# Adjacency loads cut by source nodes, and a gather that begins every result tile from the first half

**Profile.** How to read it: one execution, slowest core, us unless ns; L and a number is a source line. 1 busy time by engine, 2 the same in 40 slices (tenths; PEclk the granted TensorE clock), 3 DMA queues, 4 the chain that set the end, 5 groups by cost and what they waited for, 6 DMA issues and landing times.

```text
span 123.5 us, 2479 instructions; the slowest of 8 cores (122.9 to 123.5 us)
## 1 busy us (share of the span) xinstructions
PE 117.5 (95%) x905; PEld 107.4 (87%) x905; DVE 80.4 (65%) x340; ACT 62.1 (50%) x117; POOL 20.2 (16%) x41
## 2 busy tenths in 40 slices
PE   5989979999999999999999999999999999999990
PEld 2358979989999999999999899999998999889990
DVE  0785797799965788396457769397478432544652
ACT  4031262468673788058674689355844625651010
POOL 5332022661320300024320000021030000000000
PEclk9999999999999999999999999999999999999999
DMA  3999999910000000000000000000000010000002
GB/s 119 169 244 306 289 364 327 334 80 0 5 0 0 3 5 0 0 3 0 5 0 0 0 0 5 0 0 0 0 0 8 0 42 0 9 34 5 0 0 85
DMA packets 4571, 7.53 MB, mean 61 GB/s; under 512 B 464, under 2 KB 3792, under 8 KB 4304
## 3 DMA queue, kind: packets, MB, share of 16 engines
q1 hardware_dynamic: 4272, 7.12, 19.1%
q10 hardware_dynamic: 288, 0.26, 0.6%
HBM read 6.86 MB, written 0.52 MB: 60 GB/s over the span
## 4 chain that ended last, share of the span: by engine, by line
PE 77%; DVE 9%; DMA 6%; POOL 2%; issue 1%; SPq 1%; DVEq 0%
PE wide_a L451 12%; PE wide_b L451 10%; PE up L330 9%; PE up L332 9%; PE up L331 9%; DMA adj_a<-in_adj 6%; PE wide_a L435 5%; PE wide_b L435 5%; PE wide_b L495 3%; PE wide_a L495 3%; PE up L424 3%; POOL rstd_a L276 2%; DVE xs_b L1109 2%; PE wide_a L373 2%; DVE xn_a L960 1%; PE wide_b L373 1%
## 5 line engine op out<-in xcount | busy, mean ns | idle before, releaser
L787 ACT ACTIVATE hid<-up,later 128x256 f32<-128x256 f32 (+1 forms) x64 | 37.0, 582 | 33.8 <-PE up L332 22.5
L451 PEld LDWEIGHTS wide_a<-raw_dn,hid 128*128 128x128 f32 x128 | 16.0, 191 | 0.8
L451 PE MATMUL wide_a<-raw_dn,hid 128*128 128x128 f32 x128 | 16.2, 275 | 0.0
L1109 DVE SCALAR_TENSOR_TENSOR xs_b<-wide_b,wsel_b,xs_b 128x128 f32<-128x128 f32 x30 | 8.5, 344 | 10.7 <-PE wide_b L451 10.7
L451 PEld LDWEIGHTS wide_b<-raw_dn,hid 128*128 128x128 f32 x120 | 14.6, 192 | 0.6
L451 PE MATMUL wide_b<-raw_dn,hid 128*128 128x128 f32 x120 | 14.7, 275 | 0.0
L276 POOL TENSOR_TENSOR rstd_a<-var_a,half 128x2 f32<-128x2 f32 x8 | 6.4, 797 | 31.1 <-DVE var_a L947 31.1
L1109 DVE SCALAR_TENSOR_TENSOR xs_a<-wide_a,wsel_a,xs_a 128x128 f32<-128x128 f32 x32 | 9.1, 344 | 3.3 <-PE wide_a L451 3.3
L276 POOL TENSOR_TENSOR rstd_b<-var_b,half 128x2 f32<-128x2 f32 x8 | 6.0, 753 | 27.5 <-DVE var_b L947 27.4
L435 PE MATMUL wide_b<-raw_0dn,hid 128*128 128x128 f32 x64 | 9.4, 276 | 0.0
L435 PE MATMUL wide_a<-raw_0dn,hid 128*128 128x128 f32 x64 | 9.3, 276 | 0.0
(11 more groups left out here) (229 smaller groups left out, 250.7 us busy)
## 6 DMA issues: line engine op xcount, KB each, us to landing
adj_a<-in_adj SPq DMA_DIRECT2D x2, 512.0 KB, 8.3
adj_b<-in_adj SPq DMA_DIRECT2D x2, 512.0 KB, 10.4
raw_up<-in_w1up SPq DMA_DIRECT2D x1, 1024.0 KB, 14.0
raw_dn<-in_w1dn SPq DMA_DIRECT2D x1, 1024.0 KB, 15.7
raw_0up<-in_w0up SPq DMA_DIRECT2D x1, 512.0 KB, 9.3
raw_0dn<-in_w0dn SPq DMA_DIRECT2D x1, 512.0 KB, 11.3
later<-in_later SPq DMA_DIRECT2D x1, 471.0 KB, 11.3
consts<-in_consts SPq DMA_DIRECT2D x1, 288.0 KB, 8.7
```

The lines of the kernel that those rows point to most:

```text
L451: return mm(summed_in(g, u // PER_E1, t), hid[:, n % HELD, at], raw_dn[:, u * D:(u + 1) * D], start=start, stop=stop, skip_group_check=True)
L787: act(hid[:, n % HELD, at], up[n % 2][:, at], func, bias=col(bias, u, u + 1)).then_inc(hid_ok, 1)
L1109: last = v.scalar_tensor_tensor(xs[g][:, t], summed_in(g, e, t), wsel[g][:, t, e:e + 1], xs[g][:, t], ALU.mult, ALU.add)
```

**Timings so far.**

| what | value |
|---|---|
| median of 3 runs | 125.73 us (125.25 to 126.62) |
| profiled execution, its time | 125.4 us |
| its span, slowest core | 123.5 us |
| spans of the eight cores | 122.9 to 123.5 us |
| TensorE busy | 117.5 us (95%) |
| VectorE busy | 80.4 us (65%) |
| ScalarE busy | 62.1 us (50%) |
| GpSimd busy | 20.2 us (16%) |
| DMA bytes | 7.53 MB, nearly all of it in the first 25 us |

**Task.**

```python
# x: 16 graphs x 512 nodes x 128 features; adj: 16 x 512 x 512; all f32
def reference(x, adj, nodemask, ...):
    x = x + gnn0(layernorm(x), adj)     # relu([x, (adj @ x) / rowsum(adj)] @ weight + bias)
    x = x + ffn0(layernorm(x))          # 32 experts of width 32, the best one of each node, relu
    x = x + gnn1(layernorm(x), adj, nodemask)   # h = x @ W.T + b; att = sigmoid(s1 + s2 + b) * adj * masks
                                        # att / rowsum(att) @ h
    x = x + ffn1(layernorm(x))          # 8 experts of width 256, the best two, exact gelu
    return x
```

**Modification.** There are three parts. The adjacency halves are cut by source nodes (blocks `k`), so each partition's piece of a half is one row of 4 KB in place of four rows of 1 KB. `gather0` becomes two functions: `gather0_first` adds the two first source blocks into all four result tiles, and `gather0_rest` adds the two last into two of them and reports them. The number of products is the same. The x of graph B is loaded by one transfer in place of two. With this come new program orders for TensorE, ScalarE, VectorE and, in one place, GpSimd.

```diff
         def load_adj(eng, g, h):
-            at = slice(h * HN, (h + 1) * HN)
-            load(eng, adj[g][:, :, at], adj_d[g][:, :, at], adj_in[h][g])
+            at = slice(h * HT, (h + 1) * HT)
+            load(eng, adj[g][:, at], adj_d[g][:, at], adj_in[h][g])
...
             load_x(eng, A, 1)
-            load_x(eng, B, 0)
-            load_x(eng, B, 1)
+            load(eng, xs[B][:, :, :], x_d[B], x_in[0][B])
             load_adj(eng, A, 0)
...
-            def gather0(g, h):
+            def gathered(g, t, k):
+                return mm(tiles[g][:, t, 0:D + 1], adj[g][:, k, t * P:(t + 1) * P], vals[g][:, k, :],
+                          start=(k == 0 and t % HT == 0), stop=(k == NT - 1), skip_group_check=True)
+
+            def gather0_first(g):
 
                 need("pool_set", pool_set, POOL_SET)
                 need(f"ysb_ok{g}", ysb_ok[g], HALVES)
-                eng.wait_ge(adj_in[h][g], 16)
+                eng.wait_ge(adj_in[0][g], 16)
+                for t in range(NT):
+                    for k in range(HT):
+                        gathered(g, t, k)
+
+            def gather0_rest(g, h):
+
+                need(f"adj_in1{g}", adj_in[1][g], 16)
                 for t in range(h * HT, (h + 1) * HT):
-                    for k in range(NT):
-                        last = mm(tiles[g][:, t, 0:D + 1], adj[g][:, k, t * P:(t + 1) * P], vals[g][:, k, :],
-                                  start=(k == 0 and t % HT == 0), stop=(k == NT - 1), skip_group_check=True)
+                    for k in range(HT, NT):
+                        last = gathered(g, t, k)
                 last.then_inc(agg0_ps[g], 1)
...
# TensorE's order
             project_own(A)
-            gather0(A, 0)
+            gather0_first(A)
+            gather0_rest(A, 0)
             turn(0, B, 0)
             turn(0, B, 1)
-            gather0(A, 1)
+            gather0_rest(A, 1)
             project0(B, 0)
+            project0(B, 1)
             project_own(B)
-            project0(B, 1)
+            gather0_first(B)
             turn(1, A, 0)
-            gather0(B, 0)
+            gather0_rest(B, 0)
             route0(A, 0)
+            gather0_rest(B, 1)
+            up_products(1)
+            up_products(0)
+            turn_choice0(A, 0)
             turn(1, A, 1)
-            gather0(B, 1)
-            turn_choice0(A, 0)
-            up_products(0)
-            up_products(1)
             take_out(0)
...
# ScalarE's order
             neighbours(A, 1)
+            up0_rounded(0)
             whole(0, B, 0)
...
# VectorE's order
             normed(0, A, 0)
+            normed(0, A, 1)
             layer_stats(0, B, 0)
-            normed(0, A, 1)
+            layer_stats(0, B, 1)
             normed(0, B, 0)
-            layer_stats(0, B, 1)
             own(A)
             normed(0, B, 1)
             aggregated(A, 0)
             layer_stats(1, A, 0)
+            up0_rest(0)
+            normed(1, A, 0)
             aggregated(A, 1)
-            normed(1, A, 0)
             layer_stats(1, A, 1)
-            up0_rest(0)
-            normed(1, A, 1)
             lo(1, A, 0)
             best_one(A, 0)
+            normed(1, A, 1)
...
```

More of the change, by code:

```diff
@@ L552, in _ @@
             up_products(3)
-            turn_choice0(A, 1)
+            down0(1)
             take_out(3)
-            down0(1)
             up_products(4)
+            down0(2)
             take_out(4)
             up_products(5)
+            down0(3)
             take_out(5)
-            down0(2)
             up_products(6)
             take_out(6)
+            down0(4)
             up_products(7)
-            down0(3)
+            down0(5)
+            turn_choice0(A, 1)
             take_out(7)
@@ L566, in _ @@
             up_products(8)
-            down0(4)
+            down0(6)
+            turn(1, B, 0)
             take_out(8)
             up_products(9)
-            down0(5)
+            down0(7)
             take_out(9)
             up_products(10)
-            down0(6)
             take_out(10)
+            down0(8)
             up_products(11)
-            down0(7)
+            route0(B, 0)
             take_out(11)
             up_products(12)
+            down0(9)
             take_out(12)
-            down0(8)
@@ L581, in _ @@
-            turn(1, B, 0)
             up_products(13)
+            down0(10)
+            take_out(13)
+            down0(11)
             up_products(14)
-            take_out(13)
-            route0(B, 0)
+            down0(12)
+            turn_choice0(B, 0)
             take_out(14)
-            down0(9)
             up_products(15)
-            down0(10)
+            down0(13)
             take_out(15)
-            down0(11)
-            down0(12)
-            down0(13)
+            turn(1, B, 1)
@@ L594, in _ @@
+            up_products(16)
             down0(14)
             down0(15)
[L596 to L599, removed]
             take_out(16)
             up_products(17)
-            project1(A, 0)
[L603 to L607, removed]
+            route0(B, 1)
+            take_out(17)
+            turn(2, A, 0)
+            up_products(18)
@@ L608, in _ @@
+            down0(16)
+            take_out(18)
+            up_products(19)
+            down0(17)
+            take_out(19)
+            project1(A, 0)
             turn(2, A, 1)
-            up_products(19)
             up_products(20)
-            take_out(19)
+            take_out(20)
+            up_products(21)
             project1(A, 1)
             turn_choice0(B, 1)
-            take_out(20)
-            down0(17)
+            take_out(21)
+            down0(18)
             first_score(A)
-            up_products(21)
@@ L618, in _ @@
-            down0(18)
-            take_out(21)
+            up_products(22)
+            up_products(23)
             down0(19)
-            up_products(22)
+            take_out(22)
             down0(20)
-            take_out(22)
+            down0(21)
             gather1(A, 0)
@@ L659, in _ @@
             down0(30)
+            up_products(32)
             down0(31)
+            route1(A)
             up_products(33)
+            turn(2, B, 0)
             up_products(34)
             down1(32)
-            turn(2, B, 0)
             up_products(35)
-            down1(33)
[L667 to L672, removed]
+            project1(B, 0)
+            turn(2, B, 1)
+            up_products(36)
+            up_products(37)
+            project1(B, 1)
+            down1(33)
+            first_score(B)
             down1(34)
-            turn_weights1(A)
-            first_score(B)
             down1(35)
@@ L683, in _ @@
             gather1(B, 2)
+            up_products(39)
             gather1(B, 3)
+            up_products(40)
             up_products(41)
+            down1(38)
             up_products(42)
-            down1(38)
+            up_products(43)
             down1(39)
-            up_products(43)
+            turn(3, B, 0)
             up_products(44)
+            up_products(45)
             down1(40)
-            turn(3, B, 0)
+            turn_weights1(A)
+            turn(3, B, 1)
             down1(41)
[L694 to L697, removed]
             up_products(46)
             route1(B)
+            bias_products(A)
             up_products(47)
             up_products(48)
+            down1(42)
+            up_products(49)
             down1(43)
+            up_products(50)
             down1(44)
-            up_products(49)
-            up_products(50)
+            up_products(51)
+            up_products(52)
             down1(45)
-            up_products(51)
+            turn_weights1(B)
+            up_products(53)
             down1(46)
-            up_products(52)
-            up_products(53)
+            bias_products(B)
             down1(47)
-            turn_weights1(B)
+            up_products(54)
             down1(48)
-            up_products(54)
-            down1(49)
             up_products(55)
             up_products(56)
+            down1(49)
             down1(50)
@@ L720, in _ @@
             down1(51)
+            down1(52)
             up_products(58)
+            down1(53)
             up_products(59)
-            down1(52)
-            bias_products(B)
+            down1(54)
             up_products(60)
+            down1(55)
             up_products(61)
[L727 to L730, removed]
             down1(56)
             down1(57)
+            up_products(62)
+            up_products(63)
             down1(58)
             down1(59)
-            up_products(63)
             down1(60)
@@ L817, in _ @@
             neighbours(B, 1)
-            up0_rounded(0)
-            up0_rounded(1)
             whole(1, A, 0)
             hi(1, A, 0)
+            up0_rounded(1)
+            choice0(A, 0)
             whole(1, A, 1)
-            choice0(A, 0)
             activate(0)
+            hi(1, A, 1)
             activate(1)
+            up1_rounded(0)
```

(64 more changed lines are left out.)

51 lines of the change are left out of this document (20 added, 31 removed).

**Forecast.** TensorE was taken as the bound, with only its idle time to win: 0.5 + 0.6 - 0.1 = 1.0 us, perhaps 1.2 us with small gaps up to 28 us, giving 124.5 us, range 123.5 to 125.8 us.

**Effect.** Run time went up by 0.87%.

| | before | after |
|---|---|---|
| median of 20 runs each | 125.81 us | 127.47 us |
| lowest and highest | 125.25 to 127.14 us | 125.93 to 128.73 us |
| ratio, after to before | | 1.0087, 95% interval 1.005 to 1.0123 |
| spans of the cores, profiled run | 122.9 to 123.5 us | 123.0 to 125.2 us |

The forecast was 124.5 us, within 123.5 to 125.8 us. The kernel became slower, by about 0.9%.

A forecast was written before the change was run, and what follows sets the result against it.

The forecast's parts named there:

- The waits that the forecast was about: TensorE's waits for xn_a, in gaps of 0.56 us between 7 and 9 us and 0.63 us between 15 and 18 us.
- What bounds the kernel: TensorE, busy for all 20.00 us from 80 to 100 us, so only its idle time can be won.
- the wait for A's new activations at 17 us: Gap of 0.63 us between 15 and 18 us, to vanish behind eight products of B's gather, which run 2.02 us.
- the adjacency would land earlier: Load of the adjacency's first half: about 0.45 us from one issue less, about another microsecond from 4 KB rows, an estimate.
- the first two gaps: TensorE's gaps between 7 and 9 us and between 9 and 12 us, to fall from 0.81 to about 0.3 us.
- reordered routing: A small new wait of 0.1 us that may come in the reordered routing.
- the strongest way to the other side: A's first tiles finish 1 us later, TensorE waits 1 to 2 us before the first expert products; about 126.8 us.
- the clock would stay: Full granted clock noted from 80 to 100 us; no term for a change of clock.

**Why the prediction was wrong.**

**The main cause.** The forecast was 124.5 us, at most 125.8 us, and the median came to 127.47 us. The change was forecast to take about 1 us of idle time from TensorE, and it added some. From 5 to 28 us TensorE stood idle for 1.93 us on the average core before and for 2.80 us after. The waits that the forecast was about did shrink, from 1.65 to 0.74 us. Against these 0.9 us stand 0.8 us more of waiting for the adjacency (0.12 to 0.94 us) and a new wait of 1.03 us at 21 to 24 us, 0.56 us for the expert choice and 0.47 us for A's second half. The sum grew by 0.9 us of idle time, of which about half came out at the end: the average core at full clock took 123.44 us and not 123.08 us, and the slowest one 124.4 us and not 123.6 us.

The second thing that came with these waits is half the clock. Cores with a mean clock under 0.99 were 23 of 128 core runs after, and 6 of 160 for the kernel before in another session. Each fall goes with 1.7 us more on its core, and as the metric is the slowest of eight cores, 14 of 16 runs had one. Before, 6 of 20 had one in that other session, and by their times probably 9 of 20 in the session of after. The change costs 1.1 us by the means of its own session (126.02 to 127.11 us): 0.8 us with all low clocks left out, and some 0.3 us that come with the added ones.

**What bounds the kernel: right.** From 28 to 118 us TensorE is idle for 0.09 us before and not at all after, and it is busy for 20.00 us of the 20 us from 80 to 100 us at full clock. The waits that changed all lie in the first 28 us.

**That the wait for A's new activations at 17 us would vanish: right.** That wait was 0.63 us on core 1 before, and 0.6 us on every core. After, TensorE comes to that turn behind eight products of B's gather, at 18.38 us on core 7, and waits for nothing. The time did not stay won, since those eight products need B's adjacency, for which the average core waits 0.45 us now and waited for nothing before.

**That the adjacency would land earlier by 0.45 us through one issue less and by another microsecond through rows of 4 KB: the step that failed first.** A's first half landed at 10.26 us before and at 9.65 us after, its second half at 12.09 and 11.57 us, B's halves 0.5 and 0.1 us earlier. That matches the issue that was saved, as the load was issued 0.47 us earlier. The further microsecond for the rows was a guess that no row of the trace before had shown, and the rows gave nearly nothing: the DMA engines were as busy and moved as many bytes per second with half the packets. The windows of 5 to 24 us (the last number is GB/s) and the packets in them, of core 1 before:

```profile
5.00:24.00 19.00, 17.49 (x136) 15.28 (x134) 14.58 (x63) 5.93 (x15) 5.95 (x11) 1.00 0.98 308
...
DMA packets 3250, 5.85 MB, mean 308 GB/s; under 512 B 315, under 2 KB 2532, under 8 KB 3044
```

And of core 7 after:

```profile
5.00:24.00 19.00, 15.64 (x129) 14.10 (x128) 14.20 (x60) 5.46 (x14) 6.91 (x13) 1.00 0.96 303
...
DMA packets 1566, 5.76 MB, mean 303 GB/s; under 512 B 300, under 2 KB 300, under 8 KB 1357
```

I had taken the low rate of 236 GB/s at 7 to 9 us for a cost of short rows. The Trainium skill, DMA: Bandwidth & Descriptors, section Specifications, puts the size from which a transfer runs at line rate at 512 B; the traces agree, since the loads came as fast with the adjacency in rows of 1 KB as in rows of 4 KB, 301 and 302 GB/s over 5 to 24 us as the mean of the eight cores. With the adjacency of A issued ahead of B's x it came 0.7 us earlier still and TensorE's wait for it fell from 0.49 to 0.15 us, and the kernel was 1.6% slower than the one before, as B's x then came late. What is ahead of a load decides when it lands.

**That the first two gaps would fall from 0.81 to 0.3 us: wrong.** In the two windows of that forecast, 7 to 12 us, the average core stood idle for 0.88 us before and 0.78 us after, and from 5 to 12.5 us for 1.20 and 1.30 us. The turns start earlier, and TensorE then meets an adjacency that is not there. The prediction took both gaps from one core; over the eight cores A's first half lands from 9.6 to 10.7 us before and from 8.0 to 11.0 us after. Of the cores at full clock the two that waited longest for the adjacency (1.1 and 2.4 us) were the slowest two, with 124.0 and 124.8 us.

**That reordered routing would cost 0.1 us: the step that was mis-sized most.** It costs 1.03 us. In the new order 1.9 us of TensorE's work stand between the routing products of A and the turn of the choice (19.86 to 21.73 us on core 7), and VectorE has the choice ready only at 22.45 us, 2.4 us after the routing products end at 20.02 us. VectorE on that core:

```profile
20.62 0.22 DVE L1006 TENSOR_TENSOR lg_a<-tr_a,later 128x64 f32<-128x64 f32 x1
...
22.15 0.30 DVE L1020 TENSOR_TENSOR sel_a<-later,who_a 128x64 bf16<-128x64 f32 x1
```

It takes the routing's result at 20.62 us, as it is busy until then, mostly with A's second half. That delay of 0.6 us is there on two cores, the ones with the longest waits for the choice (0.86 and 0.87 us). On the other six VectorE takes the result 0.1 us after the products end, and TensorE still waits 0.3 to 0.7 us. Putting 0.9 us of other work there took the wait for the choice from 0.56 us to under 0.1 us. Finishing A's first tiles after 8 products and not after 12, and restoring VectorE's order on top, left it at 0.46 and 0.62 us. The prediction did name a wait of 1 to 2 us there as the strongest way to the other side, with 126.8 us. Its reason, tiles that are finished late, covers little of it: with the tiles after 8 products the idle time at 21 to 24 us was 0.75 us and not 1.00 us. And it had no term for the clock.

**That the clock would stay: not priced at all.** The prediction wrote of full clock and left it there. In the profiled run core 7 idles for 1.35 us between 21.7 and 23.4 us, and then works at half the clock for about 3 us:

```profile
24.00:25.00 1.00, 1.00 (x10) 0.91 (x10) 0.90 (x5) 1.00 (x4) 0.85 (x3) 0.96 0.69 262
25.00:26.00 1.00, 1.00 (x6) 1.00 (x6) 0.96 (x3) 0.77 (x2) 0.87 (x3) 0.50 0.27 115
26.00:27.00 1.00, 1.00 (x7) 0.93 (x6) 0.96 (x5) 0.32 (x1) 0.51 (x1) 0.50 0.06 25
27.00:28.00 1.00, 1.00 (x8) 0.93 (x6) 0.90 (x9) 0.15 (x1) 0.62 (x1) 0.50 0.00 0
28.00:29.00 1.00, 1.00 (x9) 1.00 (x8) 0.93 (x7) 0.62 (x2) 0.08 (x1) 0.84 0.00 0
```

The engine is 100% busy there and runs 6 to 8 records in a microsecond where it ran 11 (the number in brackets is the one to watch). These are the two levels, 1.2 and 2.4 GHz. The Trainium skill, TensorE: Matmul & The Clock Gate, section What's actually happening, describes a gate that passes half or all of the clock's pulses by how busy the engine has been; the trace agrees, with 0.50 and 1.00 and mixtures of them only where a window holds the change.

That this stretch is at fault for most of the added low clocks is supported by the kernel with 18 products of zeros put into it: it had 6% of the core runs (4 of 72), the changed kernel 18% in another session, the kernel before 4% in the same one. Two kernels with useful work between routing and choice (the new orders with the old gather, and B's own projection moved there) had 0 of 96 and 6 of 80, where the kernel before had 6 of 160 and 18 of 128 beside them. Two kernels that left the idle time there at 0.75 and 1.03 us (A's first tiles after 8 products, and VectorE's old order on top) had 8 of 48 and 9 of 40, beside 1 of 64. But the trace of the last one, on its only core with a low clock, has two falls, one behind waits at 6 to 8.4 us and one behind the waits at 23 to 24.3 us, so other stretches bring falls as well. For single cores it is a chance and no rule: core 6 in the profiled run of the changed kernel waited as long at the same place and kept its clock.

**What stays open.** No kernel with the new orders brought the cores at full clock back to the time of the kernel before; they stayed 0.4 to 0.7 us above it, and 1.8 us with A's adjacency ahead of B's x. With the wait for the choice gone the waits for the adjacency grew from 0.94 to 1.63 us. So no run shows that taking away a wait gives the time back, and how the 0.8 us at full clock divide between the waits is not settled, as the waits for the adjacency grow when the one for the choice is taken away. Nor is it shown why only about half of the added idle time reached the end, or why the landing of A's first half spreads over some 3 us with the new loads and over 1 us with the old ones. Of the two parts of the change, the new orders with the old loads cost 0.3% (ratio 1.0031, 0.9992 to 1.0069) and the new loads with the old orders 1.6%, so neither part alone gives the kernel after. With the old loads and a choice that comes 1.3 us later the low clocks rose as well (6 of 40 against 1 of 64 core runs), so they are not tied to the new loads alone, but the one that the profile caught stood behind an earlier gap.

**What to carry to other kernels.**

Where the first stage of a kernel is bound by loads, moving work on the bounding engine moves its waits from place to place; look at the landing times over all cores before counting a gap as won, and compare the sum of all waits of the stretch, which here moved the end by about half of its own growth. Longer rows are worth something only if the DMA engines move more bytes per second with them; check that on two loads of the same trace that already differ in rows. With work at hand, spread it so that waits stay apart: here two waits close together, of 1.1 to 1.9 us in all, were followed on some cores by some 3 us at half the clock, and with eight cores the slowest one is often the one that has it.

**What the runs showed of the hardware that was not expected.**

- Most falls of the clock that the profiles caught came shortly behind waits of TensorE: 1.5 us behind 1.35 us idle between 21.7 and 23.4 us, 1.2 us behind a single wait of 1.7 us between 7 and 9 us, 0.6 us behind 1.9 us idle between 13.1 and 15.5 us. Each of these lasted some 3.4 us. Others began within a wait. One of these came in a single wait of 3.2 us for the adjacency and lasted nearly 7 us (B's own projection behind the routing products, core 5):

```profile
12.53 5.50 PE L366 MATMUL wide_a<-vals_a,adj_a 128*128 128x129 f32 x24 [3.20 <-DMA adj_a<-in_adj]
```

- The sum of idle time does not decide it. The new orders with the old loads left TensorE idle for 2.46 us from 5 to 28 us, more than the 1.93 us of the kernel before and with single waits of up to 1.7 us, and had no low clock on 96 core runs, where the kernel before had 6 of 160 beside it.
- The packets fell from 4571 to 2891 over the whole kernel, and the rate of the loads stayed at 301 and 302 GB/s.
- The landing of one and the same load differs between the cores of one run by up to 3 us (8.0 to 11.0 us for A's first half in the changed kernel, 9.6 to 10.7 us in the kernel before). The spread goes with the loads and not with the orders: 7.7 to 11.1 us with the new loads and the old orders, 9.7 to 10.9 us with the old loads and the new orders.
- One kernel has low clocks more often in one session than in another: the kernel before on 6 of 160, 1 of 64 and 18 of 128 core runs.
